# Row sums from a second load of the adjacency, an earlier first convolution in two periods, and another order of positions

## What was changed

The row sums no longer come from products with ones. The adjacency is loaded a second time, not transposed, in 8 tiles, and ScalarE sums each tile with its accumulator: 5 tiles after the first relu of period 0, 3 after the first half of its last relu. In the periods 1 and 2 the first convolution starts at step 2 instead of step 6 and its linear part at step 0. A partition now holds four adjacent positions of x and of the result, so that loads and stores have runs of 2 KB instead of 512 B; the adjacency is permuted to this order by the host, and the columns of `state` are laid out to fit.

```diff
-                             x[0, c * CH:(c + 1) * CH, :].rearrange("(n p) d -> p n d", p=P)).then_inc(x_first_in[c], 16)
+                             x[0, c * CH:(c + 1) * CH, :].rearrange("(p i) d -> p i d", p=P)).then_inc(x_first_in[c], 16)
...
+            def rows(tiles):
+                for n in tiles:
+                    if n == NT - 1:
+                        sp.wait_ge(rows_summed, 1)
+                    sp.dma_start(rows_stage[n], adj_rows[n * P:(n + 1) * P, :]).then_inc(rows_in[n], 16)
+
+            rows(range(EARLY_ROWS))
             sp.wait_ge(adj_lo_ready, NT)
             sp.wait_ge(deg_step, NT)
             for b in range(1, B):
-                sp.dma_start(xa[:, b, :, :],
-                             x[b].rearrange("(n p) d -> p n d", p=P)).then_inc(x_second_in if b == 1 else x_rest_in, 16)
+                sp.dma_start(xa[:, b, :, :].rearrange("p (c i) d -> p c i d", c=NC),
+                             x[b].rearrange("(c p i) d -> p c i d", c=NC, p=P)).then_inc(x_second_in if b == 1 else x_rest_in, 16)
+                if b == 1:
+                    rows(range(EARLY_ROWS, NT))
...
-                    sp.dma_start(out[b, c * CH:(c + 1) * CH, :].rearrange("(n p) d -> p n d", p=P),
+                    sp.dma_start(out[b, c * CH:(c + 1) * CH, :].rearrange("(p i) d -> p i d", p=P),
...
+            def sum_rows(tiles):
+                for n in tiles:
+                    act.wait_ge(rows_in[n], 16)
+                    act.activation(rows_stage[n], rows_stage[n], ACT.Identity,
+                                   accum_out=rowsum[:, n:n + 1]).then_inc(rows_summed, 1)
...
-                        if k == 7:
+                        if k == (5 if lstm is not None and back is None else 7):
                             second_features(front, 0)
...
                         if k == 9 and back is None:
                             second_features(front, 1)
+                            if front.loop is None and front.base == 0:
+                                sum_rows(range(5))
                         if k == 11:
                             last_features(front, 0)
+                            if front.loop is None and front.base == 0:
+                                sum_rows(range(5, NT))
...
-            def row_sums(c, tiles):
-
-                pe.wait_ge(h2_ready, c + 1)
-                for n in tiles:
-                    pe.matmul(acc[c][:, :], ones_r[:, :], adj_hi[:, n, c * CH:(c + 1) * CH], start=n == 0, stop=False)
-                    last = pe.matmul(acc[c][:, :], ones_r[:, :], adj_lo[:, n, c * CH:(c + 1) * CH], start=False,
-                                     stop=n == NT - 1)
-                if NT - 1 in tiles:
-                    last.then_inc(rowsum_ps, 1)
...
-                second = front is not None and front.loop is None and front.base == 1
+                early = front is not None and back is None and not start
...
-                        if second:
-                            row_sums(0, ALL_TILES)
...
-                    if k == 1:
-                        if back is not None:
-                            normalised_lo(back, 0)
+                    if k == 1 and back is not None:
+                        normalised_lo(back, 0)
+                    if k == (0 if early else 1):
                         if front is not None:
                             linear(front, 0, 0)
                             linear(front, 0, 1)
...
-                    if k in (2, 4) and second:
-                        row_sums(1, FIRST_TILES if k == 2 else LAST_TILES)
...
+                    elif early:
+                        if k == 2:
+                            convolution_hi(front, 0, 0)
+                        if k == 4:
+                            convolution_lo(front, 0, 0)
+                        if k in (6, 7):
+                            convolution_hi(front, 0, 1, FIRST_TILES if k == 6 else LAST_TILES)
...
-        x=x, adj_t=adj.T, wg0=L0_gnn_Wg0, wg1=L0_gnn_Wg1, bg0=L0_gnn_bg0[None, :], bg1=L0_gnn_bg1[None, :],
+        x=x, adj_t=adj.T[order][:, order], adj_rows=adj[order], wg0=L0_gnn_Wg0, wg1=L0_gnn_Wg1, bg0=L0_gnn_bg0[None, :], bg1=L0_gnn_bg1[None, :],
```

More of the change, by code:

```diff
@@ L31, with tile_order, state_column @@
 TW = RUNS * RUN
+EACH = RUNS // TPC
+BLOCK = EACH * RUN
+def tile_order():
+    return [CH * c + TPC * p + i for c in range(NC) for i in range(TPC) for p in range(P)]
+def state_column(r):
+    return (TPC - 1 - r % TPC) * BLOCK + r // TPC
 class Step:
@@ L59, in kept @@
         return [r for r in self.runs if all(r % q != e for q, e in later)]
-FIRST_CONSTS, CONSTS, CONSTS_SET = 3, 15, 5
+FIRST_CONSTS, CONSTS, CONSTS_SET = 3, 15, 4
 EARLY_TILES = 4
+EARLY_ROWS = 4
 SPILLED = B // 2
@@ L139, in at_most, with program @@
     return min(value, limit) if isinstance(value, int) else value
-def program(nc, x, adj_t, wg0, wg1, bg0, bg1, wih_t, whh_t, bih_t, bhh_t, w1_t, b1_t, g1_t, be1_t,
+def program(nc, x, adj_t, adj_rows, wg0, wg1, bg0, bg1, wih_t, whh_t, bih_t, bhh_t, w1_t, b1_t, g1_t, be1_t,
             w2_t, b2_t, g2_t, be2_t, ident_in, out):
@@ L175, in program @@
         z = nc.alloc_sbuf_tensor_at("z", [P, B, T], F32, offset=z_at)
-        state = place("state", [P, TW])
+        state = place("state", [P, TW + EACH])
         rec = place("rec", [P, GW])
@@ L192, in program @@
         y_lo = place("y_lo", [P, NT, H], F32R)
+        rows_over_f = nc.alloc_sbuf_tensor_at("rows_over_f", [P, 2, T], F32, offset=at[0])
         f_hi = place("f_hi", [P, NT, D], F32R)
@@ L199, in program @@
         agg_lo = place("agg_lo", [P, T], F32R)
+        rows_more = place("rows_more", [P, T])
         hb = place("hb", [P, 4, CH])
@@ L204, in program @@
         ones = place("ones", [P, P])
-        ones_r = place("ones_r", [P, P], F32R)
         wg = place("wg", [P, 2, H])
@@ L241, in program @@
         w1_stage = hb[:, 3, 0:F]
+        rows_stage = [rows_over_f[:, 0, :], rows_over_f[:, 1, :], rows_more[:, :], spread[:, :], state[:, 0:T]]
+        rows_stage += [gate[:, 2 * q:2 * q + 2, :].rearrange("p q t -> p (q t)")[:, 0:T] for q in range(2)]
+        rows_stage.append(rows_stage[0])
         whh_stage = [whh_first_stage[:, 0:CH], whh_first_stage[:, CH:T], cand[:, 0:CH]]
@@ L248, in program, with in_order @@
         small = ps[6:8]
-        in_order = state[:, :].rearrange("p (a r) -> p r a", r=RUNS)
+        def in_order(runs):
+            at = state_column(runs[0])
+            if len(runs) == 1:
+                return state[:, at:at + EACH * (RUN - 1) + 1:EACH].unsqueeze(1)
+            if runs[1] - runs[0] == TPC:
+                return state[:, at:at + BLOCK].rearrange("p (a e) -> p e a", e=EACH)
+            apart = state_column(runs[1]) - at
+            return state[:, at:at + EACH * apart].rearrange("p (e w) -> p e w", w=apart)[:, :, 0:BLOCK:EACH]
         def hid_bank(n, front):
@@ L275, in program @@
         adj_in = [sem(f"adj_in{n}") for n in range(NT)]
+        rows_in = [sem(f"rows_in{n}") for n in range(NT)]
+        rows_summed = sem("rows_summed")
         first_consts_in = sem("first_consts_in")
@@ L282, in program @@
         w_hi_ready, w_lo_ready = sem("w_hi_ready"), sem("w_lo_ready")
-        deg_step, rowsum_ps, dinv_diag, dinv_ps, dinv_ready = (
-            sem("deg_step"), sem("rowsum_ps"), sem("dinv_diag"), sem("dinv_ps"), sem("dinv_ready"))
+        deg_step, dinv_diag, dinv_ps, dinv_ready = (
+            sem("deg_step"), sem("dinv_diag"), sem("dinv_ps"), sem("dinv_ready"))
         ln_stats, ln_moments, ln_veps, ln_rstd = (
@@ L376, in _ @@
             pool.memset(ones[:, :], 1.0).then_inc(consts_set, 1)
-            pool.memset(ones_r[:, :].bitcast(F32), 1.0).then_inc(consts_set, 1)
             pool.memset(minus_half[:, :], -0.5).then_inc(consts_set, 1)
@@ L394, in stage @@
                 if front is not None and front.loop is None and front.base == 1:
-                    pool.wait_ge(deg_step, NT + 5)
+                    pool.wait_ge(deg_step, NT + 2)
                     pool.tensor_tensor(dinv[:, :], deg[:, 2, :], minus_half[:, :], ALU.pow).then_inc(dinv_diag, 1)
@@ L435, in keep @@
                 kept = st.kept()
[L436 to L440, removed]
+                for runs in [kept] if len(kept) == EACH else [[r] for r in kept]:
+                    first = st.runs.index(runs[0])
+                    act.activation(in_order(runs), st.by_run(rec)[:, first:first + len(runs), :], ACT.Identity)
             def gates(g, k):
@@ L471, in last_features @@
                 by_run = h2[:, :].rearrange("p (r a) -> p r a", a=RUN)
[L472 to L478, removed]
-                                         ACT.Relu)
-                    t += rows * n
+                by_tile = acc[c][:, :].rearrange("p (i s) -> p i s", i=TPC)
+                whole = P // EACH
+                for first, end in [(0, EACH)] if c == 0 else [(0, 1), (1, EACH)]:
+                    a, r = divmod(c * CH + TPC * first, RUNS)
```

(68 more changed lines are left out.)

## The computation

```python
h = relu(layernorm(x))
h = relu(adj @ (h @ Wg0 + bg0))          # first convolution, per graph
h = relu(adj @ (h @ Wg1 + bg1))          # second convolution
for p in 1..4:                           # LSTM over windows of p positions,
    h[:, p-1::p] = lstm_last(p, windows) # its last state replaces h there
x = x + h
f = relu(layernorm(x))
A = adj + I
deg = A.sum(axis=0) + A.sum(axis=1) - diag(A)
A_hat = A * rsqrt(deg)[:, None] * rsqrt(deg)[None, :]
out = batchnorm(relu(batchnorm((A_hat @ f) @ W1.T + b1)) @ W2.T + b2)
x = x + out
```

## The kernel as it stood

| | |
|---|---|
| time, median of 3 runs | 709.04 us (708.86 to 709.55) |
| the profiled execution: time, span | 711.38 us, 709.4 us |
| TensorE matmul, busy | 671.4 us (95%) |
| VectorE, busy | 507.9 us (72%) |
| ScalarE, busy | 327.2 us (46%) |
| the chain that ended last | TensorE 75%, VectorE 12%, issue 7%, ScalarE 3% |
| mean granted clock of TensorE | 0.983 |
| HBM read, written | 15.03 MB, 8.39 MB |

### Profiler output for the unedited kernel

The page is one execution under the profiler, slowest core; times in us unless marked ns, Lnnn a source line. Parts: engine busy times, 40 slices in busy tenths (PEclk is TensorE's granted clock), DMA queues, the critical chain, the costliest instruction groups (busy, mean ns, idle before and its releaser), DMA issues.

```text
span 709.4 us, 11779 instructions
## 1 busy us (share of the span) xinstructions
PE 671.4 (95%) x3860; PEld 587.2 (83%) x3860; DVE 507.9 (72%) x1353; ACT 327.2 (46%) x715; POOL 36.3 (5%) x46
## 2 busy tenths in 40 slices
PE   7988999799999999999999999999999999999975
PEld 7767888688898899988999899888988988878434
DVE  5866676777668776877687767876787477777675
ACT  5406445534354544454454554453545455432925
POOL 1010001010101010011001100110010001010000
PEclk9999999899999999999999999999999999999997
DMA  8740000000000000001000100010000000003308
GB/s 310 201 101 1 1 1 0 1 1 1 1 0 1 30 31 1 1 14 48 0 0 0 59 0 0 0 59 0 1 1 1 1 0 1 1 1 94 144 0 237
DMA packets 25561, 23.95 MB, mean 34 GB/s; under 512 B 2224, under 2 KB 19504, under 8 KB 25520
## 3 DMA queue, kind: packets, MB, share of 16 engines
q1 hardware_dynamic: 23360, 22.81, 9.9%
q10 hardware_dynamic: 2160, 0.61, 0.4%
HBM read 15.03 MB, written 8.39 MB: 33 GB/s over the span
## 4 chain that ended last, share of the span: by engine, by line
PE 75%; DVE 12%; issue 7%; ACT 3%; DMA 1%; POOL 1%; DVEq 0%; POOLq 0%; SPq 0%; ACTq 0%
PE bank L960 12%; PE bank L945 12%; PE bank L883 11%; PE bank L946 11%; PE bank L885 11%; PE bank L884 11%; PE bank L911 3%; PE bank L938 2%; DVE rec L675 1%; ACT cell_tanh L454 1%; DVE unsplit L698 1%; ACT gate L449 1%; DVE norm L587 1%; PE bank L954 1%; DVE cell L664 1%
## 5 line engine op out<-in xcount | busy, mean ns | idle before, releaser
L449 ACT ACTIVATE gate<-bank,bias 128x258 f32<-128x258 f32 (+1 forms) x392 | 171.5, 504 | 203.1 <-PE bank L885 202.3
L883 PE MATMUL bank<-state_hi,wih_hi 128*128 128x258 f32 (+1 forms) x392 | 122.3, 312 | 9.4 <-DVE state_lo L562 5.8
L884 PE MATMUL bank<-state_lo,wih_hi 128*128 128x258 f32 (+1 forms) x392 | 118.2, 302 | 0.0
L885 PE MATMUL bank<-state_hi,wih_lo 128*128 128x258 f32 (+1 forms) x392 | 118.2, 302 | 0.0
L945 PE MATMUL bank<-adj_hi,y_hi 128*128 128x512 f32 x256 | 101.6, 397 | 1.4 <-DVE y_hi L560 1.4
L946 PE MATMUL bank<-adj_lo,y_hi 128*128 128x512 f32 x256 | 100.9, 394 | 0.0
L675 DVE TENSOR_TENSOR rec<-gate,cell_tanh 128x258 f32<-128x258 f32 (+1 forms) x104 | 48.8, 470 | 54.5 <-ACT cell_tanh L454 54.5
L883 PEld LDWEIGHTS bank<-state_hi,wih_hi 128*128 128x128 f32 x392 | 74.5, 190 | 14.8 <-DVE state_lo L562 7.0
L454 ACT ACTIVATE cell_tanh<-cell 128x258 f32<-128x258 f32 (+1 forms) x112 | 50.5, 451 | 68.9 <-DVE cell L664 48.2
L884 PEld LDWEIGHTS bank<-state_lo,wih_hi 128*128 128x128 f32 x392 | 74.8, 191 | 2.9 <-issue 0.2
L885 PEld LDWEIGHTS bank<-state_hi,wih_lo 128*128 128x128 f32 x392 | 74.5, 190 | 0.0
(11 more groups left out here) (150 smaller groups left out, 1157.4 us busy)
## 6 DMA issues: line engine op xcount, KB each, us to landing
hidden_scratch<-hb SPq DMA_DIRECT2D x16, 256.0 KB, 2.0
hidden<-hidden_scratch SPq DMA_DIRECT2D x4, 1024.0 KB, 9.5
out_dram<-xa SPq DMA_DIRECT2D x16, 256.0 KB, 3.0
xa<-adj_t_dram SPq DMA_DIRECT2D x7, 512.0 KB, 9.0
xa<-x_dram SPq DMA_DIRECT2D x7, 512.0 KB, 7.2
xa<-x_dram SPq DMA_DIRECT2D x2, 256.0 KB, 4.8
h<-adj_t_dram SPq DMA_DIRECT2D x1, 512.0 KB, 10.8
whh_first_stage<-whh_t_dram SPq DMA_DIRECT2D x2, 256.0 KB, 11.0
```

Source lines behind the costliest of these rows:

```text
L449: act.activation(gate[:, q, st.own], gate_ps[q][:, 0:n], ACT.Tanh if q == CELL else ACT.Sigmoid, bias=bias[:, (st.p - 1) * GATES + q:(st.p ...
L883: pe.matmul(bank, a_hi, b_hi, start=first, stop=False)
L884: pe.matmul(bank, a_hi, b_lo, start=False, stop=False)
L885: return pe.matmul(bank, a_lo, b_hi, start=False, stop=last)
```

## A guess before measuring

TensorE was taken as the bound, with a ScalarE and VectorE latency chain heading early periods and x's first load bounding the start; 1.8 + 5.0 + 3.7 + 4.5 + 0.5 = 15.5 us gave 693.5 us, between 687 and 701.

## Measured

Change in run time: -0.78%.

| | before | after |
|---|---|---|
| time, median | 708.97 us (708.86 to 709.55, 4 runs) | 703.85 us (702.59 to 704.19, 4 runs) |
| ratio, 95% interval | | 0.9922 [0.9901, 0.9943] |
| profiled execution: span | 709.4 us | 702.7 us |
| granted clock of TensorE, mean | 0.983 | 0.987 |
| TensorE busy | 671.4 us | 663.8 us |

A forecast was written before the change was run, and what follows sets the result against it.

The forecast's parts named there:

- the first half of the row sums: Ahead of period 1's transposes: holds TensorE 5.5 us at a slow start; removal counted 5.0 us, the next work starting cold.
- further products inside period 1: Other half of the row sums, where TensorE is the chain: 16 products advancing 0.23 us each, removal gives 3.7 us.
- the move in period 2: Head of period 2, 126.69 to 137.35 us: sixteen moved convolution products of 0.23 us fit the gap, counted 3 us.
- the load of x: Head of the chain, 6.07 us for 0.5 MB: runs of 2 KB instead of 512 B shorten it by about 1.8 us.
- In period 1 the move: Period before period 2: moved convolution products fill gaps there too, counted 1.5 us.
- the second adjacency load: Added 4 MB of adjacency, falling where ScalarE waits for the first graph's second convolution: counted nothing.
- The eight ScalarE sums: About 1.24 us each, falling where ScalarE waits for the second convolution of the first graph: counted nothing.
- the feared delay of x of the second graph: Strongest way to slower: second adjacency load delays it, sums hold the relu, 15 us or more, 711 us; slower: 0.03.
- The stores: Output end: the result's stores take 3.0 us to land; longer runs should shorten the last by 0.5 us.

## Review

### Why the prediction was wrong

The direction was right, the size was not: 15.5 us were forecast and 5.1 us came (708.97 to 703.85 us). The main cause of the gain is that the first half of the row sums, which stood alone on the chain, is gone. What failed was to price work inside the periods by the engine that the chain names, and to take a stretch in which the chain runs through other engines for free time of TensorE. By the traces, the gain is 3.8 to 5.35 us from the first half of the row sums and 2.0 us from faster stores, less 1.3 us in period 2, 0.9 us in period 0 and 0.6 us in the periods behind. The terms that did not come are 3.7 us for further products inside period 1, 3.0 us for the move in period 2 and 1.8 us for the load of x.

- **The main cause of the gain was seen rightly.** The first half of the row sums, 16 products ahead of period 1, was forecast at 5.0 us. It took 5.35 us in the profiled execution of the kernel before (47.15 to 52.50 us), where ten products ran at the lower clock, and 3.80 us in an execution where all ran at the upper. With 12 of the 16 left out of the kernel before, that kernel alone became 2.9 us faster (706.25 us). So 5.0 us is the upper end, read from an execution that was slow there.
- **The step that failed: that 16 further products inside period 1 count 0.23 us each (3.7 us) because the chain of waits names TensorE there.** They counted nothing. With 12 of those 16 left out of the kernel before it took 709.78 us, and period 1 took 71.19 us with or without them. They ran while the LSTM's next step waited for VectorE's split and ScalarE's gates; without them TensorE waited 5.3 us in that part of the period instead of 3.0 us, and step 5 began only 0.06 us earlier. The chain had named TensorE because the last of the products ended just behind the wait that they covered.
- **That the moved convolution fills a gap of 10.7 us in period 2, for 3 us, failed in the same way.** In that stretch the chain runs through ScalarE and VectorE, but TensorE idled for only 4.35 us of it. At the new place 3.8 us of waits are left ahead of the moved products, since the linear part that moved with them goes ahead of the LSTM's step 1 and delays VectorE's residual from 5.09 to 6.89 us after the state transposes (so in all the traces; no run moved the linear part alone). And at the old place, between the steps 6 and 8, the products had covered a line of VectorE work (LSTM steps and a layer norm); TensorE now waits 1.33 and 1.13 us there. Period 2 took 46.26 us with the move, and 45.34 and 44.39 us in two kernels with the convolution put back there: a loss of 0.9 to 1.9 us by the traces, which the medians do not separate (703.85 us with the move in period 2, 702.50 us without). With eight products put back between the steps 6 and 7 the first of the two waits went and period 2 took 45.26 us.
- **In period 1 the move was worth more than the 1.5 us forecast, but against a base that the removal had made worse.** With all row sums gone and the convolution left at its old place, period 1 took 73.30 us, longer than the 71.19 us before: the waits took the place of the products, and the granted clock fell to 0.79 over the steps 2 to 6, where it had been 1.00. The move in this period alone took the whole from 705.02 to 702.50 us, 2.5 us, and period 1 to 71.06 us. Removal and move together were forecast at 5.2 us and gave 0.2 us in the profiled execution (70.97 us).
- **That everything up to the first convolution hangs on the load of x was wrong.** The 1.8 us forecast for it was an estimate whose size no row gave, and the 6.07 us that it starts from is the landing of the second half of x in one late execution: the first convolution started there at 18.81 us, and at 16.74 and 16.87 us in two others with the same period 0. With x landing in 3.3 us it started at 16.16 us, about half a microsecond earlier. There TensorE waits 1.97 us for ScalarE's relu, which stands behind the rounding of the first adjacency tile, and that tile landed at 11.98 us. A still faster x would gain little.
- **That the second adjacency load counts nothing was wrong.** Four of its tiles go out ahead of the small constants, which landed after 7 to 8 us instead of 2.0 to 2.6 us; TensorE waited 1.3 us for them ahead of the second convolution. With these four tiles sent later the constants landed in 2.1 to 3.0 us again and period 1 began 1.1 us earlier. The eight ScalarE sums themselves fell into idle time, as forecast, and the feared delay of x of the second graph did not come: VectorE began on it without a wait.
- **The stores gained more than forecast**: the output stage went from 18.66 to 16.70 us against 0.5 us forecast. The forecast priced the landing of the last store (3.0 us before, 2.0 us after), but in the kernel before the stores filled the DMA engines during the whole stage (busy share 1.03 at 285 GB/s from 694 to 708 us); after, the share was 0.79 at 306 GB/s (688 to 701 us). So their pace counted too; no run parts it from the landing.
- **Not settled:** from period 3 on, a period takes 75.20 us instead of 75.02, 0.6 us in all. TensorE waits alike in both traces there, and no run isolated it.

The first landing of x and the clock of the row sums were read from one execution, and the range of 687 to 701 us had no room for a gap that closes over removed work.

### What to carry to other kernels

Before pricing products that a change removes, look at the wait behind them: if the next work of the engine waits for another engine's result, the products are cover and cost nothing, whatever engine the chain names. Before moving work into a gap, count the engine's own idle time there, and look at what the moved work delays when it goes ahead of a step of the chain. When cover is moved, add up what the other engines do in a row at the old place, and leave there as much as that line needs. And send small loads that the next stage waits for ahead of a bulk prefetch, also when the two go out on different queues.

### What the runs showed of the hardware

**Fewer products, slower products.** TensorE's granted clock fell in stretches with waits and rose again during dense work. The first products after the waits in period 2 of the kernel after (start us, busy us, engine, line, what):

```profile
127.64 0.47 PE L995 MATMUL bank<-adj_hi,y_hi 128*128 128x512 f32 x1 [1.24 <-issue]
...
128.27 0.63 PE L995 MATMUL bank<-adj_hi,y_hi 128*128 128x512 f32 x1
128.70 0.63 PE L996 MATMUL bank<-adj_lo,y_hi 128*128 128x512 f32 x1
...
131.58 0.40 PE L995 MATMUL bank<-adj_hi,y_hi 128*128 128x512 f32 x1
131.82 0.39 PE L996 MATMUL bank<-adj_lo,y_hi 128*128 128x512 f32 x1
```

They start 0.43 us apart at the lower of the two levels (1.2 GHz) and 0.23 us apart at the upper (2.4 GHz). That a period can get 2.1 us longer (73.30 against 71.19 us) when 16 products leave it was not expected. Nor does the same wait always end alike: behind 2.62 us of idleness ahead of period 1 the row sums ran at a granted clock of 0.55 in the profiled execution of the kernel before (47.2 to 50.7 us; 16 products took 5.35 us) and of 1.00 in a kernel with the same program up to there (45.1 to 48.9 us; 3.80 us). The Trainium skill, page "TensorE: Matmul & The Clock Gate", section "HAM oscillation — how this bites in real kernels", tells of waits for a DMA between groups of products that let the clock fall so that the next group starts slow; here the same is seen with waits for VectorE and ScalarE.

**Small loads behind large ones.** Loads of 0.5 to 8 KB on ScalarE's queue took 7.1 to 8.7 us to land while 2 MB of row tiles went out on SyncE's queue, and 2.1 to 3.6 us when those went out later. The Trainium skill, page "DMA: Bandwidth & Descriptors", section "Queues, rings and completion order", says that both queues are rows on the same 16 DMA engines, which serve them in turn; that the second queue is no way around the first agrees with these numbers. Why a load of half a kilobyte lands 5 us later there, no run shows.
